# First cross attention: the last key of four batches added by one matmul of contraction 4

## The chip, the cores and the metric

The kernel runs on one core of a Trainium2 chip. The metric is the device time of one execution in microseconds. The engines are named as in the profile: PE is TensorE's matmul, PEld its weight load, DVE is VectorE, ACT is ScalarE, POOL is GpSimd and SP is SyncE, which here issues the DMA loads.

## What is computed

The kernel computes two layers of a perceiver: a cross attention, a self attention and a mixture of experts, twice, on 128 batches of 32 tokens of width 128. The change lies in the first cross attention, where the 32 queries of a batch attend over its 257 keys. Cut from the reference:

```python
q = jnp.einsum('bsd,ed->bse', input_seq, Wq) + bq
k = jnp.einsum('btd,ed->bte', condition_seq, Wk) + bk
v = jnp.einsum('btd,ed->bte', condition_seq, Wv) + bv
scores = jnp.einsum('bse,bte->bst', q, k)      # 32 queries, 257 keys per batch
attn = jax.nn.softmax(scores, axis=-1)
attended = jnp.einsum('bst,bte->bse', attn, v)
...
x = x + _L0_xattn_ref(_layernorm(x, axis=-1), ctx_1024, ...)
```

## The kernel before

A tile is 128 tokens, that is four batches of 32 queries (`BPT` = 4). A group is four tiles (`TPG` = 4), and there are eight groups. The six stages run one after the other with a barrier between them; the first is `cross_attention_0`. The order of the work on each engine is written out by hand: the function `turns` calls `turn(g, ...)` for each group, and each engine's `turn` lists what it does for that group, with some work for the next group mixed in (`pe_zT`, `query`, `query_key` on PE; `copy_zT`, `copy_q`, `copy_qk` on ACT) and the output projection of the group before (`pe_OT`, `pe_y`). Engines wait for one another on semaphores only.

For each tile t of a group the steps are these. PE: `scores` (L551) multiplies the queries by the 257 keys of each batch, four matmuls into four groups of 32 output rows of one bank; a small matmul (L553) adds the column for the bias. DVE: `find_shift` (L705, L708) takes the row maximum. ACT: `exponential` (L647) writes `probs`, 128 rows of 257 probabilities, and reads its accumulator for the row sums. PE: `transpose_probs` (L562) transposes the first 256 columns in two pieces, and L563 transposes the 257th, one column, into one row. ACT: `copy_probsT` copies that row (`lastprobT`, L658) and the two pieces (`probsT`, L659) to SBUF. PE: `attend` (L582) multiplies them by the keys in natural order: for each of the four batches two matmuls of contraction 128 (`keysN`), and then a matmul of contraction 1 for the last key (`lastkeys`), which lies on one partition. All add into 32 rows of bank 6 each. DVE: `normalise` (L719, L721) divides by the row sum into `O`, which frees bank 6 for the next tile (`att.o_ready`).

On PE a turn's tail is: `attend` of tile 0, `scores` of tile 3, `transpose_probs` of tile 2, `query_key`, `attend` 1, `transpose_probs` 3, `attend` 2, `attend` 3. SP loads `keysT` and `keysN` for each tile and `lastkeys` once for a group, behind the loads of the four tiles. The constant `headcol` (128x4) holds a 1 where a row's batch within the tile equals the column and 0 elsewhere; it is in SBUF for another stage.

Of the kernel before, what the change touches and what calls it, by code (L numbers as in the profile page):

```python
# [23 lines left out]
ACT = mybir.ActivationFunctionType  # L24
AX_X = mybir.AxisListType.X

P = 128
BATCH, SEQ, D = 128, 32, 128
KEYS = 257
TOKENS = BATCH * SEQ  # L30
TILES = TOKENS // P
TPG = 4
GROUPS = TILES // TPG
GT = TPG * P
BPT = P // SEQ
# [62 lines left out]
def build(nc, a, out):  # L98
    with ExitStack() as ctx:
# [25 lines left out]
        def C(name):  # L125
            at, w = CONST[name]
            return const[:, at:at + w]
# [285 lines left out]
        def is_first(g):  # L413

            return isinstance(g, int) and g == 0
# [31 lines left out]
        def cross_attention_0():  # L447
# [4 lines left out]
            with ExitStack() as mine:  # L452
                def sb(name, shape, dt=F32):
                    return mine.enter_context(nc.sbuf_tensor("c0_" + name, shape, dt))

                def sem(name):
                    return stage_sem("c0_" + name)

                att = Output(sem)
                keysN = sb("keysN", [P, TPG, BPT, 2, D])  # L460
                lastkeys = sb("lastkeys", [1, TPG * BPT * D])
                qT2 = sb("qT2", [P, 2, GT])
                qkT = sb("qkT", [P, 2, GT])
                probs = sb("probs", [P, 2, KEYS])
                probsT = sb("probsT", [P, 2, 2, P])
                lastprobT = sb("lastprobT", [1, 2, P])
                top = sb("top", [P, TPG])
                shift = sb("shift", [P, TPG])
                total = sb("total", [P, TPG])
# [8 lines left out]
                scores_ready = [sem(f"scores_ready{t}") for t in range(TPG)]  # L478
                shift_ready = sem("shift_ready")
                exp_done = [sem(f"exp_done{k}") for k in range(2)]  # L480
                probsT_ready = [sem(f"probsT_ready{k}") for k in range(2)]
                probsT_copied = [sem(f"probsT_copied{k}") for k in range(2)]
                tile_attended = [sem(f"tile_attended{t}") for t in range(TPG)]
# [6 lines left out]
                with nc.Block() as block:  # L490
                    @block.sync
                    def _(sp):
                        def load(g):
                            if not is_first(g):

                                sp.wait_ge(tile_attended[TPG - 1], g)
                            sp.dma_start(lastkeys[:, :], a["lastkeys"][:, bass.ds(g * (GT // SEQ * D), GT // SEQ * D)]
                                         ).then_inc(lastkeys_loaded, 16)

                        def load_tile(g, t):  # L500
                            b0 = g * (TPG * BPT) + t * BPT
                            if not is_first(g):

                                sp.wait_ge(scores_ready[t], g)
                            sp.dma_start(keysT[:, t, :], a["ctxT"][:, bass.ds(b0 * KEYS, BPT * KEYS)]
                                         ).then_inc(keysT_loaded[t], 16)
                            if not is_first(g):
                                sp.wait_ge(tile_attended[t], g)
                            sp.dma_start(keysN[:, t, :, :, :].rearrange("p j c d -> p (j c d)"),
                                         a["ctxN"][:, bass.ds(b0 * (2 * D), BPT * 2 * D)]  # L510
                                         ).then_inc(keysN_loaded[t], 16)

                        for t in range(TPG):
                            load_tile(0, t)
                            if t == 0:

                                sp.dma_start(X[:, GT:], a["xt"][:, GT:]).then_inc(x_loaded, 16)
                                load(0)
                        with sp.Fori(1, GROUPS) as g:
                            for t in range(TPG):  # L520
                                load_tile(g, t)
                            load(g)

                        sp.dma_start(const[:, CONST_FIRST:], a["const"][:, CONST_FIRST:]).then_inc(rest_loaded, 16)
                        sp.dma_start(small[:, SMALL_FIRST:], a["small"][:, SMALL_FIRST:]).then_inc(rest_loaded, 16)
                        sp.dma_start(ew1[:, :], a["f_w1"][:, :]).then_inc(weights_loaded, 16)
                        sp.dma_start(ew2[:, :], a["f_w2"][:, :]).then_inc(weights_loaded, 16)
                        sp.wait_ge(rest_loaded, 32)

                    @block.tensor  # L530
                    def _(pe):
# [24 lines left out]
                        def transpose_probs(g, t):  # L556
                            b = probsT_bank[t % 2]
                            pe.wait_ge(exp_done[t % 2], 2 * g + t // 2 + 1)

                            pe.wait_ge(probsT_copied[t % 2], 2 * g + t // 2)  # L560
                            for c in range(2):
                                nc.tensor.transpose(b[:, c * P:(c + 1) * P], probs[:, t % 2, c * P:(c + 1) * P], C("ident"))  # L562
                            nc.tensor.transpose(b[0:1, 2 * P:3 * P], probs[:, t % 2, KEYS - 1:KEYS], C("ident")  # L563
                                                ).then_inc(probsT_ready[t % 2], 1)

                        def attend(g, t):
                            pe.wait_ge(probsT_copied[t % 2], 2 * g + t // 2 + 1)
                            pe.wait_ge(keysN_loaded[t], 16 * g + 16)
                            if t == 0:
                                pe.wait_ge(lastkeys_loaded, 16 * g + 16)  # L570

                            pe.wait_ge(att.o_ready, TPG * g + t)

                            for c in range(3):
                                for j in range(BPT):
                                    now = slice(j * SEQ, (j + 1) * SEQ)
                                    if c < 2:
                                        ps, ks = probsT[:, t % 2, c, now], keysN[:, t, j, c, :]
                                    else:
                                        at = (t * BPT + j) * D  # L580
                                        ps, ks = lastprobT[:, t % 2, now], lastkeys[:, at:at + D]
                                    mm = nc.tensor.matmul(bank[6][now, 0:D], ps, ks, start=(c == 0), stop=(c == 2),  # L582
                                                          skip_group_check=True)
                            mm.then_inc(tile_attended[t], 1)

                        def front(g):
                            pe_zT(pe, g, z_ready, zT_copied, zT_ready)
# [38 lines left out]
                    def _(act):  # L626
# [16 lines left out]
                        def exponential(g, t):  # L643
                            act.wait_ge(shift_ready, TPG * g + t + 1)

                            act.wait_ge(probsT_ready[t % 2], 2 * g + t // 2)
                            nc.scalar.activation(probs[:, t % 2, :], scores_bank[t % 2][:, 0:KEYS], ACT.Exp,  # L647
                                                 bias=shift[:, t:t + 1], accum_out=total[:, t:t + 1]
                                                 ).then_inc(exp_done[t % 2], 1)

                        def copy_probsT(g, t):
                            act.wait_ge(probsT_ready[t % 2], 2 * g + t // 2 + 1)

                            if t >= 2:
                                act.wait_ge(tile_attended[t - 2], g + 1)
                            elif not is_first(g):
                                act.wait_ge(tile_attended[t + 2], g)
                            nc.scalar.copy(lastprobT[:, t % 2, :], probsT_bank[t % 2][0:1, 2 * P:3 * P])  # L658
                            nc.scalar.copy(probsT[:, t % 2, :, :],  # L659
                                           probsT_bank[t % 2][:, 0:2 * P].rearrange("p (c k) -> p c k", c=2)  # L660
                                           ).then_inc(probsT_copied[t % 2], 1)
# [5 lines left out]

                        def turn(g, s, more, ahead):
                            exponential(g, 0)
                            if more:  # L670
                                copy_zT(g + 1)
                            exponential(g, 1)
                            if not is_first(g):
                                att.act_copy_OT(act, g)
                            exponential(g, 2)
                            copy_probsT(g, 0)
                            copy_probsT(g, 1)
                            if more:
                                copy_q(g + 1, 1 - s)
                                copy_qk(g + 1, 1 - s)  # L680
                            exponential(g, 3)
                            copy_probsT(g, 2)
                            copy_probsT(g, 3)

# [1762 lines left out]
```

## Time and profile before

| | |
|---|---|
| median of 3 runs | 1156.12 us (1149.7, 1156.12, 1158.9) |
| profiled execution | 1149.22 us, span 1147.4 us |
| busy over the span | PE 80%, PEld 57%, DVE 54%, ACT 43%, POOL 24% |
| first `scores` of turns 1 to 7 start | 33.92, 47.93, 61.88, 75.40, 88.92, 102.51, 116.11 us |
| PE's waits for the last keys | 0.42 us in turn 1, 0.36 in turn 2, 1.33 in turn 7 |
| last add of the stage ends | 136.65 us |

All times of the trace are counted from the start of the span. In a row of the timeline the columns are start, time, engine, line, operation, tile written and tiles read, sizes and count; square brackets at the end hold the idle time of the engine before that row and what ended it. A group's time runs to its modelled end, which overlaps the next group's start on PE; the distance between starts is what a step takes there. A matmul in f32 stands as two passes, each with its weight load.

### The profile page before, as it was taken

What the parts mean: (1) busy time and instruction counts of PE and PEld (TensorE: products, weight loads), DVE (VectorE), ACT (ScalarE), POOL (GpSimd) and SP (SyncE); (2) the same over time, 40 slices, a digit from 0 to 9 for tenths busy, and PEclk for the clock granted to TensorE, in tenths of its full rate; (3) what the DMA queues carried; (4) which work ended last, traced back from release to release, by engine and by line L of the source; (5) the groups of instructions that cost most, each with busy time, mean ns of one, the idle gap of its engine ahead of it and who ended that gap; (6) DMA issues with size and microseconds to landing.
All of it is one profiled execution on the core that took longest, in us unless ns stands there. A gap on an engine that the chain in (4) does not pass through costs nothing. (4 is left out here: it accounts for less than half of the span.)

```text
span 1147.4 us, 29505 instructions
## 1 busy us (share of the span) xinstructions
PE 916.6 (80%) x11588; PEld 653.7 (57%) x11588; DVE 621.7 (54%) x1969; ACT 495.9 (43%) x876; POOL 280.9 (24%) x277
## 2 busy tenths in 40 slices
PE   5999667777699999999487778758877686983994
PEld 2555346666477777777255545635555465753774
DVE  3554357885555565554456766536666656520213
ACT  2444154553345444443154555433445442741441
POOL 2110032431201101110212221123322424273352
PEclk9999678888799999999679999867878886796997
DMA  6888500000900000000223422000000004013015
GB/s 252 299 317 311 219 2 2 1 2 3 211 11 1 2 0 0 1 1 1 83 85 107 142 85 85 11 19 2 2 1 0 2 2 154 15 49 97 22 38 162
DMA packets 46069, 80.33 MB, mean 70 GB/s; under 512 B 7816, under 2 KB 28936, under 8 KB 45448
## 3 DMA queue, kind: packets, MB, share of 16 engines
q1 hardware_dynamic: 42896, 72.59, 19.9%
q0 software_dynamic: 3072, 6.33, 1.7%
q8 instruction: 71, 1.16, 0.4%
q14 instruction: 30, 0.25, 0.1%
HBM read 68.36 MB, written 10.55 MB: 69 GB/s over the span
## 5 line engine op out<-in xcount | busy, mean ns | idle before, releaser
L1103 PEld LDWEIGHTS bank<-ew,f_hidden 128*128 128x128 f32 x1024 | 124.1, 192 | 29.6 <-issue 29.6
L196 POOL TENSOR_SCALAR variance<-moments 128x4 f32<-128x4 f32 x48 | 11.0, 229 | 511.1 <-DVE moments L175 511.0
L1161 ACT ACTIVATE f_hidden<-bank,small 128x512 f32<-128x512 f32 x128 | 87.2, 687 | 104.0 <-PE bank L1092 102.2
L1103 PE MATMUL bank<-ew,f_hidden 128*128 128x128 f32 x1024 | 124.3, 275 | 0.0
L1262 DVE SCALAR_TENSOR_TENSOR X<-bank,f_share,X 128x128 f32<-128x128 f32 (+1 forms) x256 | 72.0, 344 | 95.4 <-PE bank L1103 95.4
L1092 PE MATMUL bank<-f_zT,ew 128*128 128x512 f32 x256 | 123.5, 606 | 0.0
L187 DVE TENSOR_SCALAR Z<-X,moments,rstd 128x128 f32 (+1 forms) x160 | 82.5, 577 | 32.3 <-POOL rstd L198 32.3
L322 PE MATMUL bank<-KX,QX 128*128 128x128 f32 x512 | 82.5, 310 | 0.5 <-issue 0.4
L421 PE MATMUL bank<-const,Z 128*128 128x128 f32 x128 | 28.3, 361 | 65.1 <-DVE Z L187 64.8
L322 PEld LDWEIGHTS bank<-KX,QX 128*128 128x128 f32 x512 | 70.2, 212 | 16.3 <-issue 15.8
L390 PE MATMUL bank<-VX,ST 128*32 128x36 f32 x3072 | 48.5, 206 | 30.6 <-DVE ST L348 10.9
L440 ACT ACTIVATE QX<-qT,const 128x512 f32<-128x512 f32 x96 | 64.3, 713 | 16.8 <-DVE qT L915 8.4
L337 DVE TENSOR_REDUCE top<-bank 128x16 f32<-128x512 f32 x64 | 44.1, 689 | 46.8 <-PE bank L322 46.7
L434 POOL TENSOR_TENSOR VX<-V,const 128x2048 f32<-128x2048 f32 x16 | 57.7, 3606 | 31.8 <-DVE V L923 20.4
L1092 PEld LDWEIGHTS bank<-f_zT,ew 128*128 128x128 f32 x256 | 44.5, 194 | 33.3 <-issue 31.9
L390 PEld LDWEIGHTS bank<-VX,ST 128*32 128x32 f32 x3072 | 37.1, 115 | 45.9 <-issue 22.5
L372 ACT COPY ST<-bank 128x512 f32<-128x512 f32 x64 | 37.1, 579 | 58.2 <-PE bank L363 57.1
L356 ACT ACTIVATE S<-S 128x512 f32<-128x512 f32 x64 | 40.4, 632 | 46.0 <-DVE S L341 45.8
L2085 ACT ACTIVATE f_hidden<-bank,small 128x512 f32<-128x512 f32 x64 | 43.4, 688 | 37.4 <-PE bank L1992 35.7
L421 PEld LDWEIGHTS bank<-const,Z 128*128 128x128 f32 x128 | 18.9, 183 | 68.9 <-DVE Z L187 52.2
L1587 POOL DMA_INDIRECT c_memory<-ctx_dram,c_keyid x32 | 31.6, 988 | 95.0 <-DVE c_keyid L1534 88.3
L363 PE MATMUL bank<-const,S 128*128 128x128 f32 x256 | 42.6, 291 | 13.8 <-ACT S L356 13.4
(211 smaller groups left out, 1814.0 us busy)
## 6 DMA issues: line engine op xcount, KB each, us to landing
keysT<-ctxT_dram SPq DMA_DIRECT2D x64, 514.0 KB, 5.2
c_keysN<-ctxN_dram SPq DMA_DIRECT2D x32, 512.0 KB, 5.4
f_places<-rowspace_dram SPq DMA_DIRECT2D x8, 260.0 KB, 3.4
ew<-f_w_dram SPq DMA_DIRECT2D x2, 1024.0 KB, 12.7
rowspace_dram<-zeros SPq DMA_DIRECT2D x1, 2048.0 KB, 16.0
results_dram<-zeros SPq DMA_DIRECT2D x1, 2048.0 KB, 17.7
f_w<-g_w_dram SPq DMA_DIRECT2D x1, 2048.0 KB, 9.0
out_dram<-X SPq DMA_DIRECT2D x8, 256.0 KB, 4.0
```

The source lines that it names most:

```text
L187: nc.vector.tensor_scalar(target(t), source(t), moments[:, t, 0:1], rstd[:, t:t + 1], ALU.subtract, ALU.mult).then_inc(done, 1)
L322: mm = nc.tensor.matmul(out_[:, b * P:(b + 1) * P], batch_of(QX[:, s], t, b), batch_of(KX[:, s], t, b), start=not self.causal, stop=True, ...
L337: steps.did(nc.vector.reduce_max(top16[:, t, :], view, AX_X))
L390: mm = nc.tensor.matmul(self.pv_banks[t % n][b * SEQ:(b + 1) * SEQ, q * VW:(q + 1) * VW], ST[:, k, at:at + SEQ], self.values(s, t * BPT + ...
L421: mm = nc.tensor.transpose(bank[0][:, t * P:(t + 1) * P], z[:, t, :], C("ident"))
L434: eng.tensor_tensor(VX[:, s, :, :, 0:QW].rearrange("p b q (h d) -> p (b q) h d", d=DH), V[:, :, :, :].rearrange("p b q d -> p (b q) d").un ...
L440: nc.scalar.activation(QX[:, s, :, q, :], by_batch(qT[:, :]), ACT.Copy, scale=C(mask)[:, q:q + 1]).then_inc(done, 1)
L1092: nc.tensor.matmul(bank[2 + 2 * (e % 2) + f][:, :], ew1[:, at:at + P], zT2[:, s, :], start=True, stop=True).then_inc(up_ready[f], 1)
L1103: mm = nc.tensor.matmul(bank[6 + k][:, t * D:(t + 1) * D], hidden[:, e % 4, f, t * P:(t + 1) * P], ew2[:, at:at + D], start=(f == 0), stop ...
L1161: nc.scalar.activation(hidden[:, e % 4, f, :], bank[2 + 2 * (e % 2) + f][:, :], ACT.Gelu, bias=W("f_b1")[:, 2 * e + f:2 * e + f + 1]).then ...
L1262: ins = nc.vector.scalar_tensor_tensor(out=x_tile(g, t), in0=bank[6 + k][:, t * D:(t + 1) * D], scalar=share[:, s, t, e:e + 1], in1=x_tile ...
L2085: nc.scalar.activation(hidden[:, j % 2, f, :], bank[2 + f][:, :], ACT.Gelu_apprx_tanh, bias=bias[:, f:f + 1]).then_inc(gelu_done[f], 1)
```

## The change

The 257th probability of a row is first spread into four columns by its batch: `mask_last` on ACT copies `headcol`, scaled by that probability, into a new tile `lastprobs` (128x4). PE transposes these four columns instead of one, into four rows, and ACT copies four rows instead of one. The last keys of a tile's four batches lie on four partitions instead of one behind the other on one. One matmul of contraction 4 with 128 output rows then adds all four batches' last keys, where four matmuls of contraction 1 with 32 output rows stood. `mask_last` waits on ACT for its own exponential, and PE's transpose waits for `mask_last`.

```diff
-                lastkeys = sb("lastkeys", [1, TPG * BPT * D])
+                lastkeys = sb("lastkeys", [BPT, TPG, D])
+                lastprobs = sb("lastprobs", [P, 2, BPT])
...
-                lastprobT = sb("lastprobT", [1, 2, P])
+                lastprobT = sb("lastprobT", [BPT, 2, P])
...
-                            sp.dma_start(lastkeys[:, :], a["lastkeys"][:, bass.ds(g * (GT // SEQ * D), GT // SEQ * D)]
-                                         ).then_inc(lastkeys_loaded, 16)
+                            sp.dma_start(lastkeys[:, :, :].rearrange("j t d -> j (t d)"),
+                                         a["lastkeys"][:, bass.ds(g * (TPG * D), TPG * D)]).then_inc(lastkeys_loaded, 16)
...
-                            nc.tensor.transpose(b[0:1, 2 * P:3 * P], probs[:, t % 2, KEYS - 1:KEYS], C("ident")
+                            pe.wait_ge(lastprobs_ready[t % 2], 2 * g + t // 2 + 1)
+                            nc.tensor.transpose(b[0:BPT, 2 * P:3 * P], lastprobs[:, t % 2, :], C("ident")
                                                 ).then_inc(probsT_ready[t % 2], 1)
...
-                            for c in range(3):
+                            for c in range(2):
                                 for j in range(BPT):
                                     now = slice(j * SEQ, (j + 1) * SEQ)
-                                    if c < 2:
-                                        ps, ks = probsT[:, t % 2, c, now], keysN[:, t, j, c, :]
-                                    else:
-                                        at = (t * BPT + j) * D
-                                        ps, ks = lastprobT[:, t % 2, now], lastkeys[:, at:at + D]
-                                    mm = nc.tensor.matmul(bank[6][now, 0:D], ps, ks, start=(c == 0), stop=(c == 2),
-                                                          skip_group_check=True)
-                            mm.then_inc(tile_attended[t], 1)
+                                    nc.tensor.matmul(bank[6][now, 0:D], probsT[:, t % 2, c, now], keysN[:, t, j, c, :],
+                                                     start=(c == 0), stop=False, skip_group_check=True)
+                            nc.tensor.matmul(bank[6][:, 0:D], lastprobT[:, t % 2, :], lastkeys[:, t, :], start=False, stop=True,
+                                             skip_group_check=True).then_inc(tile_attended[t], 1)
...
+                        def mask_last(g, t):
+                            act.wait_ge(exp_done[t % 2], 2 * g + t // 2 + 1)
+                            nc.scalar.activation(lastprobs[:, t % 2, :], C("headcol"), ACT.Copy,
+                                                 scale=probs[:, t % 2, KEYS - 1:KEYS]).then_inc(lastprobs_ready[t % 2], 1)
...
-                            nc.scalar.copy(lastprobT[:, t % 2, :], probsT_bank[t % 2][0:1, 2 * P:3 * P])
+                            nc.scalar.copy(lastprobT[:, t % 2, :], probsT_bank[t % 2][0:BPT, 2 * P:3 * P])
...
                             exponential(g, 0)
+                            mask_last(g, 0)
...
                             exponential(g, 1)
+                            mask_last(g, 1)
                             if not is_first(g):
                                 att.act_copy_OT(act, g)
                             exponential(g, 2)
+                            mask_last(g, 2)
                             copy_probsT(g, 0)
...
                             exponential(g, 3)
+                            mask_last(g, 3)
                             copy_probsT(g, 2)
                             copy_probsT(g, 3)
```

On ACT, from the second exponential of a middle turn to the copies of tile 1's transposes, before (`c_` stands for the stage's own tiles, and the square brackets hold the semaphores waited for):

```order
L647 ACTIVATE c_probs,c_total<-bank,c_shift 128x257 [waits c0_probsT_ready1,c0_shift_ready]
L275 COPY OT<-bank 128x512 [waits c0_OT_ready]
L644 REGISTER_ALU
L646 REGISTER_ALU [waits c0_shift_ready]
L647 ACTIVATE c_probs,c_total<-bank,c_shift 128x257 [waits c0_probsT_ready0]
L658 COPY c_lastprobT<-bank 1x128 [waits c0_tile_attended2,c0_probsT_ready0]
L659 COPY c_probsT<-bank 128x256
```

and after, at the same place:

```order
L646 ACTIVATE c_probs,c_total<-bank,c_shift 128x257 [waits c0_probsT_ready1,c0_shift_ready]
L652 ACTIVATE c_lastprobs<-const,c_probs 128x4 [waits c0_exp_done1]
L275 COPY OT<-bank 128x512 [waits c0_OT_ready]
L643 REGISTER_ALU
L646 ACTIVATE c_probs,c_total<-bank,c_shift 128x257 [waits c0_probsT_ready0,c0_shift_ready]
L651 REGISTER_ALU
L652 ACTIVATE c_lastprobs<-const,c_probs 128x4 [waits c0_exp_done0]
L662 COPY c_lastprobT<-bank 4x128 [waits c0_tile_attended2,c0_probsT_ready0]
L663 COPY c_probsT<-bank 128x256
```

A mask now stands between the second exponential and the OT copy, and between the third and the copies of tile 0; each waits for the exponential ahead of it on the same engine.

On PE, the tail of a turn from the transposes of tile 3 to the end of tile 2's `attend`, before:

```order
L562 MATMUL bank<-const,c_probs 128x128 [waits c0_probsT_copied1,c0_exp_done1]
L562 MATMUL bank<-const,c_probs 128x128
L563 MATMUL bank<-const,c_probs 1x128
L582 MATMUL bank<-c_keysN,c_probsT 32x128 [waits c0_o_ready,c0_keysN_loaded2,c0_probsT_copied0]
L582 MATMUL bank<-c_keysN,c_probsT 32x128 x7
L582 MATMUL bank<-c_lastkeys,c_lastprobT 32x128 x4
```

and after:

```order
L564 MATMUL bank<-const,c_probs 128x128 [waits c0_probsT_copied1,c0_exp_done1]
L564 MATMUL bank<-const,c_probs 128x128
L566 MATMUL bank<-const,c_lastprobs 4x128 [waits c0_lastprobs_ready1]
L580 MATMUL bank<-c_keysN,c_probsT 32x128 [waits c0_o_ready,c0_keysN_loaded2,c0_probsT_copied0]
L580 MATMUL bank<-c_keysN,c_probsT 32x128 x7
L582 MATMUL bank<-c_lastkeys,c_lastprobT 128x128
```

The third transpose has a wait of its own, with `attend` of tile 2 queued behind it, and one matmul of 128 output rows stands where four of 32 stood.

## Rows read from the trace of the kernel before

**Rows 1.** Two stretches: us; PE, PEld, DVE, ACT, POOL busy; PEclk, DMA share, GB/s:

```profile
61.90:75.40 13.50, 12.53 (x172) 7.19 (x169) 7.57 (x29) 6.12 (x20) 2.35 (x3) 1.00 0.86 315
...
124.80:135.30 10.50, 8.29 (x87) 5.01 (x87) 2.50 (x9) 2.07 (x7) 0.00 (x0) 0.50 0.57 234
```

**Rows 2.** PE's waits, turns 1 to 7: us in total, times, longest:

```profile
PE bank L582 <- DVE O L721: 4.6, 6, 0.8
PE bank L582 <- DMA c_lastkeys<-lastkeys_dram: 2.1, 3, 1.3
```

**Rows 3.** Timeline of PE in turn 3:

```profile
66.67 1.05 PE L281 MATMUL bank<-small,OT 128*128 128x128 f32 x8
67.56 0.38 PE L562 MATMUL bank<-const,c_probs 128*128 128x128 f32 x2
...
67.98 0.64 PE L582 MATMUL bank<-c_keysN,c_probsT 128*32 128x128 f32 x16
...
71.61 0.42 PE L582 MATMUL bank<-c_lastkeys,c_lastprobT 1*32 1x128 f32 x8
72.25 0.44 PE L562 MATMUL bank<-const,c_probs 128*128 128x128 f32 x2 [0.22 <-ACT c_probs L647]
72.52 0.27 PE L563 MATMUL bank<-const,c_probs 128*1 128x128 f32 x1
72.72 0.64 PE L582 MATMUL bank<-c_keysN,c_probsT 128*32 128x128 f32 x16
...
74.47 0.64 PE L582 MATMUL bank<-c_keysN,c_probsT 128*32 128x128 f32 x16 [0.76 <-DVE O L721]
75.05 0.42 PE L582 MATMUL bank<-c_lastkeys,c_lastprobT 1*32 1x128 f32 x8
75.40 0.42 PE L551 MATMUL bank<-keysT,c_qkT 128*32 128x257 f32 x4
```

**Rows 4.** Timeline of PE in the first expert stage:

```profile
311.78 1.15 PE L1078 MATMUL bank<-small,f_shareT 8*128 8x128 f32 x8
312.86 0.70 PE L1092 MATMUL bank<-f_zT,ew 128*128 128x512 f32 x1
```

**Rows 5.** Timeline of weight loads (PEld) in turn 3:

```profile
66.34 1.19 PEld L281 LDWEIGHTS bank<-small,OT 128*128 128x128 f32 x8 [0.34 <-ACT OT L275]
67.45 0.25 PEld L562 LDWEIGHTS bank<-const,c_probs 128*128 128x128 f32 x2
```

**Rows 6.** ACT's groups over the whole span: busy us, mean ns:

```profile
L440 ACT ACTIVATE QX<-qT,const 128x512 f32<-128x512 f32 x96 | 64.3, 713 | 16.8 <-DVE qT L915 8.4 <-POOL qT L1822 8.3
...
L356 ACT ACTIVATE S<-S 128x512 f32<-128x512 f32 x64 | 40.4, 632 | 46.0 <-DVE S L341 45.8 <-issue 0.2
...
L2112 ACT ACTIVATE f_coef<-f_coef 128x64 f32<-128x64 f32 x1 | 0.2, 240 | 0.0
```

**Rows 7.** Timeline of ACT in turn 3:

```profile
65.70 0.58 ACT L275 COPY OT<-bank 128x512 f32<-128x512 f32 x1
...
67.30 0.36 ACT L659 COPY c_probsT<-bank 128x256 f32<-128x256 f32 x1
...
71.99 0.20 ACT L647 ACTIVATION_READ_ACCUMULATOR c_probs<-bank,c_shift 128x1 f32 x1
72.08 0.24 ACT L658 COPY c_lastprobT<-bank 1x128 f32<-1x128 f32 x1
72.23 0.36 ACT L659 COPY c_probsT<-bank 128x256 f32<-128x256 f32 x1
```

**Rows 8.** Timeline of PE in turn 7:

```profile
122.60 0.65 PE L582 MATMUL bank<-c_keysN,c_probsT 128*32 128x128 f32 x16 [1.33 <-DMA c_lastkeys<-lastkeys_dram]
...
124.80 1.08 PE L582 MATMUL bank<-c_keysN,c_probsT 128*32 128x128 f32 x16
125.81 0.65 PE L582 MATMUL bank<-c_lastkeys,c_lastprobT 1*32 1x128 f32 x8
126.39 0.69 PE L562 MATMUL bank<-const,c_probs 128*128 128x128 f32 x2
```

More of the change, by code:

```diff
@@ L480, in cross_attention_0 @@
                 exp_done = [sem(f"exp_done{k}") for k in range(2)]
+                lastprobs_ready = [sem(f"lastprobs_ready{k}") for k in range(2)]
                 probsT_ready = [sem(f"probsT_ready{k}") for k in range(2)]
@@ L2421 @@
                                      ).reshape(P, BATCH * 2 * D),
-        "lastkeys": np.ascontiguousarray(v["ctx_1024"][:, KEYS - 1]).reshape(1, BATCH * D),
+        "lastkeys": np.ascontiguousarray(
+            v["ctx_1024"][:, KEYS - 1].reshape(TILES, BPT, D).transpose(1, 0, 2)).reshape(BPT, TILES * D),
         "ctxT": np.ascontiguousarray(v["ctx_1024"].transpose(2, 0, 1)).reshape(D, BATCH * KEYS),
```

## Prediction

> **What bounds the kernel now.** I read PE's share of one middle turn first, then PE's waits, then the timeline of that turn on PE and on ACT. The change touches only the first cross attention, the first 137 us or so of the span, eight turns of one group (512 tokens) each. In a turn from the middle TensorE is busy 12.53 of 13.50 us at a granted clock of 1.00, while DVE has 7.57 us of work and ACT 6.12; the DMA engines are busy 0.86 of the time [rows 1], and PE waits for a load in three turns only, 2.1 us together [rows 2]. So PE's own row is the thing to follow. It stands still twice in such a turn, 0.22 us before 72.25 (it waits for the fourth exponential) and 0.76 us before 74.47 (it waits for DVE to empty the one output bank) [rows 3]; everything else on PE is queued back to back. Two other engines set when PE may go on: ACT, whose copies feed the next matmul, and DVE, whose O tile frees the bank.
>
> **The four matmuls and the one.** The four matmuls of contraction 1 are eight passes of 128 columns (each f32 matmul shows two). They go to four separate groups of 32 output rows and run side by side: from their first pass to the next work on PE is 75.40 - 75.05 = 0.35 us [rows 3]. Full-width matmuls of 128 columns take (67.56 - 66.67)/4 = 0.22 us each when they follow one another [rows 3], so four in a row would have been 0.89 us. The nearest row for the new one is the bias matmul of the expert stage: contraction 8, 128 weight columns, 128 moving columns, f32. Four of them, with another kind of work ahead and behind, hold PE from 311.78 to 312.86, 1.08 us [rows 4]. Take off three that only follow, 3 x 0.22 = 0.67, and one alone is 0.41 us. That is 0.06 us **more** than the four it replaces: the moving columns stream for the same time, and one load of 128 weight columns stands ahead of them where four loads of 32 ran side by side. Bounds: 0.22 us, the follow-on price [rows 3], a gain of 0.13; and 0.41 plus another 0.11 for a load that overlaps nothing (a weight load leads its matmul by 67.56 - 67.45 = 0.11 us [rows 3, 5]), 0.52, a loss of 0.17. I take +0.06, from the row of the same kind. It counts at three of a turn's four tiles: after tile 1 PE waits anyway.
>
> The Trainium skill speaks against the change here (TensorEngine Tiling (Array Packing), section Key Properties): different tiles of the array can execute weight loads and matmuls in parallel, so four narrow matmuls are not four times the work. The trace agrees, with 0.35 us against 0.89. By the rule the sum comes out as below, a little slower; without it, as the last rival.
>
> **The added step on ACT.** `mask_last` is one ACTIVATE of 128x4 per tile, 32 in all. The trace has none of that size. From SBUF to SBUF 64 columns take 240 ns and 512 take 632, so 4 columns 187; a scale per partition adds 713 - 632 = 81 ns [rows 6]: 0.27 us. More matters how it starts. It reads what the exponential wrote, so it waits for the exponential's accumulator read to end; today the next copy starts 0.09 us after that read starts (71.99, 72.08) [rows 7]. With the step: the read ends at 72.19, 0.06 us go until the wait is passed (as PE's load starts 66.34 when the OT copy ends 66.28 [rows 5, 7]), the mask runs 72.25 to 72.52, and with the overlap of 0.09 that the two copies show, the next copy starts 72.43: 0.35 us late. Bounds: 0.21 us (no 0.06, and 187 ns) and 0.49 (the wait's 0.06 and the pointer's 81 ns twice).
>
> Where this falls in the four places of a turn:
> - After the first exponential ACT is idle until PE's transposes; hidden.
> - After the second, the OT copy starts 0.35 us late and ends 66.63 instead of 66.28; PE's first weight load of the projection starts 66.69 instead of 66.34, its matmul 66.80 instead of 66.67 [rows 3, 5, 7]. PE loses 0.13 us (0 to 0.27).
> - After the third, tile 0's second copy ends 67.30 + 0.36 + 0.35 = 68.01 [rows 7], so PE could go on at 68.07; PE, itself 0.13 late, comes there at 67.98 + 0.13 = 68.11 [rows 3]. Hidden, with 0.04 us to spare; a mask at its upper bound would cost 0.1 more here.
> - After the fourth, tile 2's second copy ends 72.23 + 0.36 + 0.35 = 72.94, and PE can start `attend` of tile 2 at 73.00 instead of 72.72 [rows 3, 7]: 0.28 us lost (0.14 to 0.42). The transpose of the masked column for tile 3 now waits for the mask too; from 72.58 on it needs its load's 0.11 and the 0.20 us from 72.52 to 72.72 [rows 3], so it is done at 72.89.
>
> DVE's work is unchanged. SP issues the same loads at the same points; the last keys come as four rows of 2 KB instead of one of 8 KB, behind the same 512 KB load, and I cost that at nothing. Behind the later end of `attend` wait the loads of the next keys, which land a turn ahead.
>
> **The sum.** A middle turn: 0.13 + 0.06 (tile 0) + 0.28 + 2 x 0.06 (tiles 2, 3) = 0.59 us. Four turns (3 to 6) give 2.36. In turns 1 and 2 the 0.13 goes into PE's wait for the last keys [rows 2]: 0.46 each, 0.92. Turn 0 has no projection, but there tile 0's copy gates PE: about 0.57. Turn 7 ends at the half clock, where the four matmuls take 126.39 - 125.81 = 0.58 us instead of 0.35 [rows 8]: 0.23 more for two passes, so some 0.34 more for a load and two passes, 0.75, a loss of 0.17 at three tiles; with 0.06 at tile 0, 0.57. Together 4.4 us, with ends at 8 x (0.14 - 3 x 0.13) = -2 and 8 x (0.27 + 0.42 + 3 x 0.17) = +10. On the profiled execution (1149.22 us, span 1147.4) this gives 1153.6. That execution lies 6.9 us under the median of the three runs, 1156.12, which spread from 1149.7 to 1158.9; the forecast is made against the median: 1156.12 + 4.4 = **1160.5 us**. A measurement of this kernel can tell about 1% (11.6 us) from no change; 4.4 us is 0.4%.
>
> **The rivals.**
> - **The clock falls in the turns' ends.** In the middle turn the granted clock is 1.00, with 0.98 us of standing still (0.22 + 0.76) between 72.03, the end of tile 1's `attend`, and 74.47 [rows 1, 3]. In turn 7 PE stood 1.33 us before 122.60, and from 124.80 the clock is at its lower level, 0.50, that is 1.2 instead of 2.4 GHz [rows 1, 8]. The change brings the idle time of a turn's end to 0.22 + 0.28 + 0.76 = 1.26 us, between the two cases. If the clock falls there in each of turns 1 to 6, an `attend` takes 126.39 - 124.80 = 1.59 instead of 75.40 - 74.47 = 0.93 us [rows 3, 8]; two of them, and the next turn's first scores at that level, are some 2 us a turn: 1160.5 + 12 = **1172**, slower. It passes 1% over the median once it comes in four turns. For it: 1.26 is near 1.33. Against it: 1.33 was one piece, here it is three with dense work between. The Trainium skill (TensorE: Matmul & The Clock Gate, section A second HAM failure mode: psum-queue depth-cycling) tells of a kernel whose small gaps between groups of matmuls made the clock go up and down; the middle turn, with its two gaps, doesn't show it.
> - **The masks are hidden and the matmul costs its columns only.** ACT is under half busy [rows 1]. If the mask starts without the wait's price and the load of 128 columns overlaps, a turn gains up to 3 x 0.13 us, less what remains of the masks: at most 8 x -0.39 = -3.1, **1153**. Against it: [rows 4] shows the load's price, and that the mask starts after the accumulator read is in the code.
> - **Four matmuls saved are four full ones.** At 0.89 us for four [rows 3] the change would save 0.89 - 0.41 = 0.48 us at each of three tiles: 1.44 us a turn, less 0.41 for the masks, times 8: -8.2, **1148**. That the four hold PE for 0.35 us [rows 3] speaks against it.
>
> **How the numbers follow.** The forecast gets 0.66, the clock rival 0.16, the hidden masks 0.12, the full price 0.03; 0.03 is left for later stages that may run otherwise. The range of 8 in 10 must reach the -2 and +10 of the sum and take in the runs' spread, and leaves out the full price and the upper half of the clock rival: 1151 to 1171. Faster by over 1% needs 1144.6 or less, which only the last cases come near: 0.02. Slower by over 1% needs 1167.7: most of the clock rival and the far end of the sum, 0.14. Within 1%: 0.84.
>
> **What would show it.** In the changed kernel's timeline of a middle turn: the one matmul 0.41 us from its first pass to the next work; the mask ACTIVATE 0.27 us, starting 0.06 us after the accumulator read; the OT copy 0.35 us later after the second exponential than now; a new wait of PE for ACT's copy before `attend` of tile 2; a turn of 14.1 us in place of 13.5; the granted clock 1.00 until the last turn. The prediction is wrong if PE waits elsewhere for ACT (the transposes of tile 0 or 1), if the clock falls in a middle turn, or if the last keys land later.

## The result

| | before | changed |
|---|---|---|
| median of 4 runs | 1156.22 us (1149.7 to 1158.9) | 1173.53 us (1168.71 to 1175.37) |
| ratio | | 1.0166, 95% interval 1.0123 to 1.0208 |
| profiled execution | 1149.22 us, span 1147.4 | 1174.68 us, span 1172.8 |
| last turn's first `scores` start | 116.11 us | 137.11 us |

The change costs 17 us, four times the 4.4 that were forecast, and the time lies outside the range: the rival in which the clock falls came true. Stretches of the changed kernel's first stage, with the columns of [rows 1]:

```profile
58.00:68.20 10.20, 9.10 (x111) 5.40 (x103) 4.56 (x15) 5.55 (x20) 1.87 (x2) 1.00 0.56 185
68.20:75.00 6.80, 6.80 (x46) 4.14 (x41) 2.97 (x14) 1.64 (x5) 0.47 (x2) 0.50 0.96 379
75.00:85.20 10.20, 9.10 (x111) 5.41 (x103) 4.56 (x15) 5.64 (x20) 1.88 (x2) 1.00 0.50 159
85.30:92.10 6.80, 6.80 (x45) 4.14 (x41) 2.96 (x14) 1.79 (x6) 0.55 (x2) 0.50 0.97 373
```

The granted clock goes from 1.00 to 0.50 (2.4 to 1.2 GHz) at 68.2 us, stays there for 6.8 us, and does the same 17.1 us later. It does so at the end of each of the seven turns 0 to 6, which last 16.9 to 17.4 us instead of 13.5 to 15.7. What PE does around the fall (rows that answer to [rows 3]):

```profile
66.00 0.64 PE L580 MATMUL bank<-c_keysN,c_probsT 128*32 128x128 f32 x16 [0.21 <-ACT c_probsT L663]
66.57 0.48 PE L582 MATMUL bank<-c_lastkeys,c_lastprobT 4*128 4x128 f32 x2
67.78 0.73 PE L580 MATMUL bank<-c_keysN,c_probsT 128*32 128x128 f32 x16 [0.73 <-DVE O L729]
68.44 0.79 PE L582 MATMUL bank<-c_lastkeys,c_lastprobT 4*128 4x128 f32 x2
69.17 1.09 PE L553 MATMUL bank<-keysT,c_qkT 128*32 128x257 f32 x8
```

It waits 0.21 us for ACT, works 1 us, waits 0.73 us for DVE, and during the next `attend` the clock falls: the one matmul, which at full clock holds PE for 0.41 us (84.28 to 84.69 in the rows further down), takes 0.73 us from 68.44 to 69.17, and the scores of the next turn 1.01 instead of 0.57 us. The stage ends 21.8 us later than in the profile before, of the 25.4 us by which the spans differ.

What the change costs apart from the clock is seen where a turn has no fall. A second profiled execution of the changed kernel has one, turn 3, from 70.40 to 84.69 at a clock of 1.00. Its rows on PE:

```profile
75.19 1.16 PE L281 MATMUL bank<-small,OT 128*128 128x128 f32 x8
76.18 0.38 PE L564 MATMUL bank<-const,c_probs 128*128 128x128 f32 x2
76.40 0.27 PE L566 MATMUL bank<-const,c_lastprobs 128*4 128x128 f32 x1
76.77 0.65 PE L580 MATMUL bank<-c_keysN,c_probsT 128*32 128x128 f32 x16
...
81.10 0.44 PE L564 MATMUL bank<-const,c_probs 128*128 128x128 f32 x2 [0.15 <-ACT c_probs L646]
81.43 0.27 PE L566 MATMUL bank<-const,c_lastprobs 128*4 128x128 f32 x1
81.92 0.64 PE L580 MATMUL bank<-c_keysN,c_probsT 128*32 128x128 f32 x16 [0.21 <-ACT c_probsT L663]
...
83.70 0.65 PE L580 MATMUL bank<-c_keysN,c_probsT 128*32 128x128 f32 x16 [0.73 <-DVE O L729]
84.28 0.48 PE L582 MATMUL bank<-c_lastkeys,c_lastprobT 4*128 4x128 f32 x2
84.69 0.66 PE L553 MATMUL bank<-keysT,c_qkT 128*32 128x257 f32 x4
```

and on ACT, of the same turn (answering to [rows 7]):

```profile
74.13 0.20 ACT L646 ACTIVATION_READ_ACCUMULATOR c_probs<-bank,c_shift 128x1 f32 x1
74.36 0.30 ACT L652 ACTIVATE c_lastprobs<-const,c_probs 128x4 f32<-128x4 f32 x1
74.57 0.57 ACT L275 COPY OT<-bank 128x512 f32<-128x512 f32 x1
...
80.85 0.20 ACT L646 ACTIVATION_READ_ACCUMULATOR c_probs<-bank,c_shift 128x1 f32 x1
81.08 0.30 ACT L652 ACTIVATE c_lastprobs<-const,c_probs 128x4 f32<-128x4 f32 x1
81.29 0.24 ACT L662 COPY c_lastprobT<-bank 4x128 f32<-4x128 f32 x1
```

The matmul holds PE for 84.69 - 84.28 = 0.41 us, the mask takes 0.30 us and the copy behind it starts 0.44 us after the accumulator read's start instead of 0.09: the forecast had 0.41 us, 0.27 us and a start 0.35 us later. The turn is 14.29 us, where the forecast had 14.1.

### The profile page after: what moved, and what is told of

The parts are those of the page before. It is cut to its first block and busy times, and to the rows that moved or that the text cites. A ratio compares the mean times of both kernels' runs of the same rounds, so it can differ in the third digit from the quotient of the medians.

```text
span 1172.8 us, 29157 instructions
## 1 busy us (share of the span) xinstructions
PE 942.4 (80%) x11396; PEld 671.7 (57%) x11396; DVE 622.1 (53%) x1969; ACT 505.7 (43%) x908; POOL 280.8 (24%) x277
## 5 line engine op out<-in xcount | busy, mean ns | idle before, releaser
L421 PE MATMUL bank<-const,Z 128*128 128x128 f32 x128 | 31.8, 397 | 67.5 <-DVE Z L187 67.2
L322 PEld LDWEIGHTS bank<-KX,QX 128*128 128x128 f32 x512 | 69.7, 212 | 17.2 <-issue 16.4
L421 PEld LDWEIGHTS bank<-const,Z 128*128 128x128 f32 x128 | 21.9, 204 | 71.3 <-DVE Z L187 55.5
## 6 DMA issues: line engine op xcount, KB each, us to landing
rowspace_dram<-zeros SPq DMA_DIRECT2D x1, 2048.0 KB, 16.4
```

Of the source, the lines that this page charges most:

```text
L322: mm = nc.tensor.matmul(out_[:, b * P:(b + 1) * P], batch_of(QX[:, s], t, b), batch_of(KX[:, s], t, b), start=not self.causal, stop=True, ...
L421: mm = nc.tensor.transpose(bank[0][:, t * P:(t + 1) * P], z[:, t, :], C("ident"))
```

## The experiments

A fall is a stretch in which the granted clock goes from 1.00 to 0.50. Falls are counted from the first rise of the clock (24 to 32 us) through the first scores of turn 7, in the profiled execution of each kernel; a quiet turn is the shortest one at full clock. The ratio is to the kernel before, with its 95% interval. The profiled times are single executions: what comes behind this stage, in code that no run changed, took between 1010 and 1022 us in these traces. So 1166.19 us of the filler kernel, the highest of its 12 times, goes with no fall in these turns: its stage ends at 146.5 us, against 158.5 in the changed kernel.

| kernel | ratio | profiled us | falls | quiet turn us |
|---|---|---|---|---|
| before, three executions | 1 | 1149.22, 1149.28, 1156.24 | 0, 0, 3 | 13.52 |
| changed, two executions | 1.0166 (1.0123 to 1.0208) | 1174.68, 1173.69 | 7, 6 | 14.29 |
| masks alone | 1.0099 (1.0063 to 1.0134) | 1166.2 | 5 | 14.05 |
| matmul alone | 1.0062 (1.0031 to 1.0093) | 1160.11 | 4 | 13.78 |
| changed, filler in the wait | 1.0028 (0.9999 to 1.0057) | 1166.19 | 0 | 14.03 |
| before, two banks | 0.9946 (0.9928 to 0.9965) | 1145.32 | 0 | 13.12 |
| changed, two banks | 0.9991 (0.9964 to 1.0019) | 1159.0 | 0 | 13.38 |
| masks on GpSimd | 1.0194 (1.0163 to 1.0225) | 1180.95 | 7 | none |
| before, more work | 1.0068 (1.0036 to 1.0100) | 1161.58 | 4 | 14.22 |
| changed, more work | 1.0153 (1.0100 to 1.0205) | 1173.9 | 4 | 14.61 |
| before, more idle | 1.0155 (1.0109 to 1.0201) | 1180.09 | 6 | none |

**The two halves of the change.** Masks alone, on the kernel before (with its 257th column still transposed as it was):

```diff
+                            pe.wait_ge(lastprobs_ready[t % 2], 2 * g + t // 2 + 1)
                             nc.tensor.transpose(b[0:1, 2 * P:3 * P], probs[:, t % 2, KEYS - 1:KEYS], C("ident")
...
                             exponential(g, 0)
+                            mask_last(g, 0)
```

> The kernel before with the mask on ScalarE added and waited for by the third transpose, and nothing else: the four matmuls of contraction 1 stay, and the masked columns are used by nobody. Theory A (the clock falls because the masks lengthen PE's standing still at a turn's end): granted clock 0.50 in part of most turns, turns of about 17 us, 1166 to 1176 us. Theory B (the clock falls because one matmul leaves TensorE less to do than the eight narrow passes did): clock 1.00 up to the last turn as in the profile before, turns of about 13.9 us, 1156 + 8 x 0.4 = 1159 us. Theory C (the same turns can have the clock fall or not, by how they happen to lie in time): some turns with a fall, not all, 1155 to 1170.

The matmul alone, on the changed kernel:

```diff
-                            pe.wait_ge(lastprobs_ready[t % 2], 2 * g + t // 2 + 1)
-                            nc.tensor.transpose(b[0:BPT, 2 * P:3 * P], lastprobs[:, t % 2, :], C("ident")
+                            nc.tensor.transpose(b[0:BPT, 2 * P:3 * P], probs[:, t % 2, KEYS - BPT:KEYS], C("ident")
...
-                            mask_last(g, 0)
```

> The changed kernel without the masks: the transpose takes the last four columns of the probabilities as they are, unmasked, so the last keys' share of the result is another one; all else as changed. Theory A: clock 1.00 up to the last turn, turns of about 13.7 us, 1156 + 8 x 0.2 = 1158 us. Theory B: clock 0.50 in part of most turns, turns of about 17 us, 1166 to 1176 us. Theory C: some turns with a fall, not all, 1155 to 1170.

Each half is slower by itself, and neither theory A nor B has it alone; both times lie in theory C's wide range, and the masks' also in theory A's. The masks cost more: of their +1.0% (11.5 us) 8 x 0.5 us are the longer quiet turns; of the matmul's +0.6% (7.2 us) 8 x 0.26 are. The rest goes with falls. With the matmul alone PE stands still a little less than in the kernel before, 0.16 and 0.73 us a turn against 0.22 and 0.76, and yet its profile has four falls: the length of these waits is not all that decides.

**The kernel before, two more executions.**

> The kernel before, unchanged, for another profiled execution of it. Theories A and B: clock 1.00 from the second turn up to the last, turns of 13.5 us. Theory C: at a time of 1155 us or more some turns show a granted clock of 0.50 and last longer than 13.6 us; at a time near 1149 none does.

> The kernel before, unchanged, a third profiled execution. Theory C (the clock of this kernel falls too, in executions that happen to lie otherwise): at 1155 us or more, one to four turns of this stage show a granted clock of 0.50 and last some 16 to 17 us. If at such a time all turns are at 1.00, the spread of the kernel before is from later stages.

The second execution was as quiet as the first, at 1149.28 us. The third, at the median time, wasn't; two of its stretches:

```profile
49.80:60.00 10.20, 9.35 (x121) 5.26 (x119) 5.95 (x25) 5.64 (x19) 2.35 (x3) 1.00 0.83 293
60.00:66.80 6.80, 6.67 (x54) 4.22 (x55) 3.00 (x15) 0.59 (x3) 0.00 (x0) 0.50 1.01 390
```

The kernel before loses its clock too, in some executions, in turns 3, 4 and 5 here, which last 16.15, 16.24 and 16.67 us. The first of these falls comes with the two waits that the quiet turns have as well:

```profile
57.90 0.44 PE L562 MATMUL bank<-const,c_probs 128*128 128x128 f32 x2 [0.22 <-ACT c_probs L647]
...
60.13 1.08 PE L582 MATMUL bank<-c_keysN,c_probsT 128*32 128x128 f32 x16 [0.76 <-DVE O L721]
```

So the change did not bring the falls in; it made a thing that happens now and then happen in nearly every turn.

**Taking the standing still away.** A matmul nobody uses, in the changed kernel's wait for DVE:

```diff
                             attend(g, 2)
+                            pe.wait_ge(att.x_done, g)
+                            nc.tensor.matmul(bank[7][:, 0:256], W("x_wqT"), small[:, 0:256], start=True, stop=True)
                             attend(g, 3)
```

> The changed kernel with one more matmul (128x128 by 256 columns, its result used by nobody) between the third and the fourth attend of a turn, where PE waits 0.73 us for VectorE: about 0.6 us of work in that wait. Theory A (idle time at the turn's end lets the clock fall) and theory B (too little work) both: clock 1.00 up to the last turn, turns of about 14.1 us, 1158 to 1163 us, though there is more work. If it stays at 1168 to 1176 with 17 us turns, the idle 0.73 us is not what lets the clock fall.

The two kernels with a second bank, so that the wait itself goes (`target(t)` is 7 for tile 2 and 6 else):

```diff
-                            pe.wait_ge(att.o_ready, TPG * g + t)
+                            if t == 2:
+                                pe.wait_ge(att.x_done, g)
+                            else:
+                                pe.wait_ge(att.o_ready, TPG * g + (2 if t == 3 else t))
...
-                                    mm = nc.tensor.matmul(bank[6][now, 0:D], ps, ks, start=(c == 0), stop=(c == 2),
+                                    mm = nc.tensor.matmul(bank[target(t)][now, 0:D], ps, ks, start=(c == 0), stop=(c == 2),
```

> The kernel before, with the output of tile 2's attend in bank 7, which is free at that point, so that tile 3's attend waits for tile 1's normalise and no longer for tile 2's: the 0.76 us of standing still go, all work stays. If the wait is only lost time: turns of 13.52 - 0.76 = 12.76 us, less what the loads then take back (TensorE may wait longer for the last keys), 1156 - 3 to 6 = 1150 to 1153 us. If the kernel before, too, has a falling clock in some of its executions, the gain is larger there: 1145 to 1150 and a smaller spread than the 1147 to 1161 of the kernel before.

> The changed kernel with the same two banks. If standing still at a turn's end lets the clock fall (theory A, and the reading that it takes the masks' and the matmul's part on top of the 0.76 us): clock 1.00 to the last turn, turns of 14.11 - 0.73 = 13.4 us, 1150 to 1157 us, no slower than the kernel before. If the clock falls for another reason, such as the one matmul itself: some 17 us turns and 1160 to 1172 us.

In all three the clock holds to turn 7. One stretch of the filler kernel:

```profile
32.20:131.20 99.00, 92.50 (x1001) 54.76 (x1001) 46.57 (x174) 49.91 (x166) 11.76 (x15) 1.00 0.84 299
```

and one of the changed kernel with two banks:

```profile
25.70:121.20 95.50, 88.92 (x994) 52.50 (x992) 47.59 (x179) 50.13 (x167) 12.85 (x16) 1.00 0.84 302
```

The filler adds a matmul of 256 columns to every turn and the kernel is 15 us faster for it (1173.5 to 1158.4, each against its own runs of before). The kernel before with two banks is the fastest of all, 0.5% under the kernel before. Its shortest turn gains 0.4 us and not 0.76, and its turns 1 to 6 together gain nothing: 82.3 us, against 82.2 and 82.0 in the two quiet executions of the kernel before, because PE now waits for loads. What it gains at the median is then read as falls that do not come: its stage ends at 132.5 us, against 136.65 and 134.4 in the two quiet executions and 142.0 in the one with three falls. PE's waits in it, turns 1 to 7:

```profile
PE bank L554 <- DMA keysT<-ctxT_dram: 3.3, 4, 1.3
PE bank L588 <- DMA c_lastkeys<-lastkeys_dram: 3.2, 4, 1.1
```

These waits, up to 1.3 us at once and some 3 or 6 us into a turn, brought no fall in this execution. So a wait of that length does not by itself bring one.

**The mask on another engine.** The same masks by `nc.gpsimd.tensor_scalar(...)` in GpSimd's order of work, none on ACT.

> The changed kernel with the masks on GpSimd instead of ScalarE, in the same places of the order. ScalarE's copies are no longer late, so PE loses what the matmul costs and what it waits for the fourth mask. As the matmul alone cost 1160 us: 1157 to 1164 us, quiet turns of 13.8 to 13.9 us, the clock at 0.50 in some turns. If the masks' delay came from the mask's duration and not from ScalarE's queue, it is as the changed kernel: 1168 to 1175.

A miss: it is no faster than the change itself (1.0194; the two intervals overlap), and the falls come in all seven turns. ACT's copies are on time. In 30 of the 32 tiles a mask starts 0.16 or 0.17 us after the accumulator read ends, and PE's third transpose behind the fourth mask starts 0.46 us after the first two instead of 0.27 [rows 3]. GpSimd's row and PE's two in turn 3, where the read ends at 82.66:

```profile
82.83 0.29 POOL L767 TENSOR_SCALAR c_lastprobs<-const,c_probs 128x4 f32<-128x4 f32 x1 [2.99 <-ACT c_probs L646]
```

```profile
82.72 0.44 PE L564 MATMUL bank<-const,c_probs 128*128 128x128 f32 x2 [0.15 <-ACT c_probs L646]
83.18 0.27 PE L566 MATMUL bank<-const,c_lastprobs 128*4 128x128 f32 x1
```

Only in turn 2 did the fourth mask come late, 0.54 us after the read, and that turn lasts 17.48 us; the others last 16.8 to 17.2. The stage ends at 158.6 us, as in the changed kernel (158.5). With the masks off ACT the falls stay.

**Longer by work, longer by waiting.** One matmul more in the middle of each turn, in the kernel before and in the changed one:

```diff
                             attend(g, 0)
+                            nc.tensor.matmul(bank[0][:, 0:256], W("x_wqT"), small[:, 0:256], start=True, stop=True)
                             scores(g, s, 3)
```

> The kernel before with one matmul more in the middle of each turn (128x128 by 256 columns, result used by nobody, between tile 0's attend and tile 3's scores): some 0.6 us of dense work, no waiting added at the turn's end. In the third look at the kernel before the clock fell at 60.0, 77.1 and 94.2 us, 17.1 us apart, while the turns with a fall lasted 16.15 to 16.7 us, so each fall came later in its turn and the fourth missed. Theory D (what the change did is to bring the length of a turn with a fall to those 17.1 us, so that the fall comes back at the same place of every turn): turns with a fall now last 16.8 to 17.3 us, five to seven of the turns have one, 1165 to 1174 us. Theory A (added standing still at the turn's end is what makes it fall): none is added, so 1156 + 8 x 0.6 = 1161 us and no more falls than before.

> The changed kernel with the same matmul in the middle of each turn. Theory D: a turn with a fall lasts 17.0 + 0.6 = 17.6 us, so the fall moves by 0.5 us a turn against the turn and does not come in every one; three to five turns with a fall, 1173.5 + 5 less 2 to 4 x 2.9, some 1167 to 1174 us, no slower than the changed kernel though each turn has 0.6 us more work. Theory A: the turn's end stands still as long as before, so a fall in every turn, 1173.5 + 5 = 1178 us or more.

and the counterpart, the kernel before with DVE later at tile 2, so that PE only waits longer:

```diff
+                            if t == 2:
+                                nc.vector.tensor_tensor(spare[:, 0:448], small[:, 0:448], small[:, 0:448], ALU.add)
                             bsteps.did(nc.vector.reciprocal(rtotal[:, t:t + 1], total[:, t:t + 1]))
```

> The kernel before with one add of 448 columns more on VectorE (its result used by nobody) ahead of tile 2's normalise, so that tile 3's attend waits some 0.5 to 0.6 us longer; no work is added on TensorE. It lengthens a turn as much as the 0.6 us of dense work did, which gave 1161.9 us and four turns with a fall. Theory A (what counts is how long PE stands still near a turn's end): falls in six or seven turns, 1168 to 1178 us. If only the turn's length counts (theory D): 1158 to 1165 us, as with the dense work.

The two runs on the kernel before tell waiting from work. Work of 0.6 us a turn costs 1.0068, hardly more than its own 5 us and a fall or so; the median is what theory A said and below theory D's range, though the profiled execution has four falls. PE's wait in the kernel with more idle time, and two of its stretches:

```profile
69.49 0.64 PE L582 MATMUL bank<-c_keysN,c_probsT 128*32 128x128 f32 x16 [1.29 <-DVE O L723]
```

```profile
60.20:70.40 10.20, 8.69 (x128) 4.85 (x128) 5.10 (x16) 4.03 (x14) 1.09 (x1) 1.00 0.55 191
70.40:77.20 6.80, 6.80 (x45) 3.89 (x41) 2.97 (x14) 2.09 (x6) 1.26 (x2) 0.50 0.89 338
```

A wait of 1.29 instead of 0.76 us, with no work added, does by itself what the change did: 1.0155, six falls, turns of 17.1 us. In the changed kernel more work in the middle brought the falls from seven or six to four, and the time stayed the same, inside theory D's range and not theory A's 1178. So theory D, that the turn's length decides how often the fall comes back, has one run for it and one against. The traces add this: falls in neighbouring turns begin 17.1 us apart in all of these kernels (once, in masks alone, 13.7). Six or seven come where a turn with a fall lasts about as long: 17.0 us in the changed kernel, 16.8 to 17.5 with the masks on GpSimd, 17.1 with more idle time. Three to five come where it lasts 16.2 to 16.8 us (before, both halves) or 17.3 and 18.1 (more work), so that each fall lies elsewhere in its turn than the one before it. That fits theory D roughly (16.8 us gave seven in one kernel, 17.3 four in another); no run changed the length of such a turn by itself, and it stays open.

The place of the work counts, too: the same matmul of 256 columns leaves the changed kernel at 1.0153 in the middle of the turn and brings it to 1.0028 in the wait for DVE.

**The changed kernel again.**

> The changed kernel, unchanged, for a second profiled execution. If the fall in all seven turns belongs to the change, it is there again: seven turns of 17 us, 1169 to 1176 us. If the first was an extreme one: fewer than six turns with a fall and a time under 1168.

Six of seven, at 1173.69 us: the first execution was no extreme.

## Why the prediction was wrong

- **The step that failed is the clock.** The sum has no term for it: the granted clock stays at 1.00 until the last turn, and the rival in which it falls got 0.16. The prediction took 1.00 for the kernel's normal state from one profiled execution, 7 us under the median; the third execution of the kernel before, at the median, has three falls, so the base was already at the edge. The spread of the runs before could have been a sign of that, though later stages spread as well. The argument that three pieces of idle time are not one of 1.33 us was wrong: 0.15, 0.21 and 0.73 us, with 1 us of work between, came with a fall in six or seven turns, and in that third execution 0.22 and 0.76 us did in three of seven.
- **The rival's price was too small**, too. Two attends and a turn's first scores at half clock gave 2 us; the clock stays down for 6.8 us, about half of a quiet turn, and a turn with a fall lasts some 2.7 us longer than a quiet one (17.0 against 14.29). In turns 1 to 6 that is 16 us of the 21.8 by which the stage ends later on the profile. Against the third execution of the kernel before, with its three falls, the stage ends 16.4 us later (158.45 against 142.04), nearly the 17 us of the medians. That the rival's 1172 us lies so near to 1173.5 is in part luck: it counted too little for a fall, on a median that held some falls already.
- **The matmul's price was right**, 0.41 us from a row of a like kind against 0.41 measured, and so was its sign: against the 0.35 us of the four narrow matmuls side by side it is the dearer form. The Trainium skill (TensorEngine Tiling (Array Packing), section Key Properties) has it that tiles of the array can execute in parallel, and 0.35 us for the four agrees. That a late tile 1 costs nothing was right only with the masks: with the matmul alone the quiet turn grew by 0.26 us, that is by all four tiles. There tile 1's normalise (ends 112.36 in turn 5) is later than tile 2's copies (112.27), and tile 2's weights are loaded from 112.47 on.
- **The masks' delay was right**: 0.35 us forecast, 0.35 measured on ACT (0.44 - 0.09); the projection lost 0.10 us (forecast 0.13), tile 2 0.28 (0.82 us from 81.10 to 81.92 against 0.47 in [rows 3], less the 0.07 that PE now waits less before 81.10).
- **The last keys' load, costed at nothing, was not free in the quiet turn** of 14.29 us instead of 14.11: 0.17 more stands before tile 0's `attend` at 76.77, where the copies had ended at 76.44. The last of the load's four packets ended at 75.97, 0.80 us before that `attend`; in the filler kernel, where the trace names a wait for this load twice, `attend` starts 0.78 us after the last packet (57.53 and 58.31, 86.13 and 86.91). So the wait is read as one for this load.
- That PE's waits near a turn's end bring the falls is shown from both sides: adding only waiting brings more of them, removing or filling the wait takes them away in the executions profiled and most of the cost at the median. Why the fall comes back in nearly every turn rather than now and then, and why the matmul alone, with no longer waits, has four, is not shown.

## What to carry to other kernels

Where PE waits a little in every turn of a loop, look at the granted clock over several executions before a change is priced, above all if the times spread or the profiled run is among the fastest: a wait near that edge can cost several times its length (here 8 x 0.53 us of added waiting cost some 18 us). Then remove the wait (here a second output bank) rather than shorten the work around it, and count a step added to an engine that feeds PE as waiting of PE, even where that engine is mostly idle. One wide matmul was not cheaper than four narrow ones that run side by side (0.41 against 0.35 us).

## What the runs showed of the hardware that was not expected

A wait of 0.5 us more in each 13.5 us turn cost 1.55%, some 18 us, while 0.6 us more work cost 0.68%; and a matmul added for nothing, in PE's wait for DVE, made the changed kernel 15 us faster. The granted clock in these stretches was 1.00 or 0.50; a fall lasted 6.8 us in most cases, with PE busy nearly all of the time in it, and falls in neighbouring turns began 17.1 us apart. A mask moved to a free engine, GpSimd, began 0.16 or 0.17 us after the data was there in 30 of 32 tiles (82.66 to 82.83), against 0.03 us on ACT itself (81.05 to 81.08).
